# Expert loop's record load moved ahead of its scatter-add, and the second weighted values moved ahead of q's transposes

## Chip, cores and metric

One core of one Trainium2 chip runs the kernel. Times are device microseconds of one execution, from several runs of the same program. One further execution was recorded by the hardware profiler; all rows below are from it.

## What is computed

The reference is one decoder layer on x of shape (8, 256, 256), three parts one after the other, each with a residual:

```python
x = x + _L0_attn_ref(_layernorm(x), ...)     # retention: ((Q K^T) * decay) V, no softmax
x = x + _L0_xattn_ref(_layernorm(x), ctx, ctx, ...)   # 16 heads of 16, rotated q and k, causal softmax
x = x + _L0_ffn_ref(_layernorm(x), gate_w, w1, w3, w2)   # 8 experts, the 2 best of each token
return x
```

For a token, an expert gives (silu(t w1) * (t w3)) w2, and the two chosen experts' results are added with the softmax weights of the gate.

## The kernel before

It has two stages. In the **batch stage** the eight batches run through a software pipeline. `stages` (L245) calls each engine's `body(s1, s2, s3, s0)`: in one iteration, batch s1 does retention and the projections of its cross-attention, s2 (one batch older) its scores and softmax, s3 (two older) the output projection, the third layer norm and the choice of experts, and s0 the statistics of the batch to come. There are seven iterations in which both s1 and s2 exist. Each engine's body is an order written out by hand, and semaphores count batches; nothing is reordered at run time.

What is near the change in an iteration: `shifted_scores` u = 0 to 5 (PE, L805 and L810) write scores to PSUM, `exp` u (ACT, L506) takes their exponentials, and `mask` u (POOL, L336) zeroes the upper triangle. `weighted_values` g (PE, L825) multiplies the values by the masked exponentials of units 3g to 3g+2; `copy_out` (ACT, L492) brings its result, pv0 or pv1, to SBUF. For s1, q comes out of PE (L737), DVE rotates it (L1195 to L1199), ACT rounds it to f16 (`round_turned`, L517), DVE takes the remainder (L1205), PE transposes both (`split_pairs` qst0 and qst1, L774), and ACT copies them to QS (`copy_pairs`, L524). The next iteration's PE begins with the transposes of a context (L728) and `scores` 0 (L788), which waits for both QS copies. For s3, DVE's `records` waits for a place and a base of each expert, POOL scatters a record per token and expert to the DRAM tensor xs (L424), and PE ends an iteration by waiting for the base.

In the **expert loop** the records lie in xs sorted by expert, 128 rows to a slot; there are 39 slots. For slot sl, POOL loads the record tile from xs into one of three buffers xrec (`load_slot`, L444). PE transposes it (`x_rows`, L1003), ACT and DVE split it into a rounded part and a remainder (`round_x` L613, `rest_of_x` L1409 and L1410; the latter also copies token number and weight into one of six buffers meta). PE makes the two up products (L1021), ACT and DVE the hidden values (L621, L1419, L628, L1423), PE the down product (L1032), DVE scales it into yw (L1460), and POOL adds yw to the rows of the output in DRAM by an indirect DMA (L450). Within iteration sl the engines work on different slots: PE does the up products of sl+2, the transposes of sl+4 and the down product of sl. At each expert change ACT (L530) and DVE (L1277) also split the next expert's weights, which SP loads (L295, L299).

What sets the order on POOL is its program: `expert_step` waits for yw of slot sl, issues the add, waits until that add has landed, and only then loads slot sl+6 (LOOK = 6), for which it also waits until DVE's count xT_lo says that the buffer's previous record, slot sl+3, has been used. DVE in its own iteration sl does, in this order: the weights' remainders where an expert changes, the hidden values of sl+2, `rest_of_x` of sl+4, and yw of sl. At its start POOL fills constants, writes two halves of a padding tile to xs (L369) and then serves the layer norms (`deviation`, L376 and L378), the first of them for ln1 of batch 0.

Of the kernel before, what the change touches and what calls it, by code (L numbers as in the profile page):

```python
# [17 lines left out]
P = 128  # L18
# [24 lines left out]
XLEAD = 4  # L43
UP_PARTS = 2
PE_UNROLL = 3
LOOK = 6
# [51 lines left out]
def build(nc, x, ctx, pos, w_q, w_k, w_v, wq, wk, wv, wo, wo_b, gate_w, w1, w3, w2, out):  # L98
    xs = nc.dram_tensor("xs", (PADROW + P, REC), F32).ap()
    out_rows = out.rearrange("b t d -> (b t) d")  # L100

    with ExitStack() as stack:
# [223 lines left out]
        def _(pool):  # L326
# [43 lines left out]

            def deviation(name, bt, mv, var, out_):


                pool.wait_ge(S["consts"], 1)
                pool.wait_ge(S[name + "_ag"], bt.c)
                nc.gpsimd.tensor_scalar(var[:], mv[:, :, 1], EPS, None, ALU.add).then_inc(S[name + "_ve"], 1)  # L376
                pool.wait_ge(S[name + "_ve"], bt.c)
                nc.gpsimd.tensor_tensor(out_[:], var[:], power[:], ALU.pow).then_inc(S[name + "_rs"], 1)  # L378
# [67 lines left out]
            def expert_step(sl, made, read, k):  # L446
                pool.wait_ge(S["tab"], 1)

                pool.wait_ge(S["yw"], made)
                pool.indirect_dma_start(  # L450
                    out=out_rows, out_offset=bass.IndirectOffsetOnAxis(ap=meta[k % UNROLL][:, 0:1].bitcast(U32), axis=0),
                    in_=yw[k % UNROLL], in_offset=None, bounds_check=last_token, oob_is_err=False,
                    compute_op=ALU.add).then_inc(S["added"], 16)

                pool.wait_ge(S["added"], 16 * made)
                if k < UNROLL:

                    pool.wait_ge(S["xT_lo"], read)
                    load_slot(sl + LOOK, k + LOOK)
# [19 lines left out]
        def _(act):  # L479
# [57 lines left out]
            def body(s1, s2, s3, s0):  # L537
# [56 lines left out]
                if s2:  # L594
                    exp(s2, 4)
                if s1:
                    round_turned(s1, "q")
                if s2:
                    exp(s2, 5)
                if s2:  # L600
                    copy_out("pv0", s2, pv[0][:], 2 * T, "pv0_sb")
# [3 lines left out]
                if s2:  # L605
                    copy_out("pv1", s2, pv[1][:], 2 * T, "pv1_sb")
# [77 lines left out]
        def _(pe):  # L684
# [216 lines left out]
            def body(s1, s2, s3, s0):  # L901
# [78 lines left out]
                if s3:  # L980
                    places(s3)
                if s1:
# [3 lines left out]
                if s2:  # L986
                    weighted_values(s2, 1)
# [117 lines left out]
        def _(dve):  # L1105
# [338 lines left out]
            def expert_step(sl, k):  # L1444
# [9 lines left out]
                if k < SLOTS - XLEAD:  # L1454
                    rest_of_x(sl + XLEAD, k + XLEAD)

                dve.wait_ge(S["y_ps"], sl + 1)
                if k >= UNROLL:
                    dve.wait_ge(S["added"], 16 * (sl - UNROLL + 1))
# [42 lines left out]
```

## Time and profile before

| what | value |
|---|---|
| median of 3 runs | 719.25 us (716.34 to 721.15) |
| the profiled execution | 719.29 us |
| its span, first to last instruction | 717.7 us |
| mean granted TensorE clock | 0.949 of full speed |
| busy: PE, DVE, ACT, POOL | 86%, 59%, 40%, 31% of the span |

The batch stage takes the span up to about 343 us, the expert loop the rest from about 351 us. Busy shares are means over both. A row of a timeline begins with its start in us and its length in us; equal instructions are merged and counted with x; what stands in brackets is the idle time of that engine ahead of it and what ended it, where the profile can say so.

### The profile page before, as it was taken

How to read it: one execution, taken by the hardware profiler on the slowest of the kernel's cores; microseconds unless marked ns; L12 is line 12 of the kernel's file. 1: busy time of each engine (PE TensorE's matmuls, PEld its weight loads, DVE VectorE, ACT ScalarE, POOL GpSimd, SP SyncE). 2: the span in 40 equal slices, each digit the busy share in tenths (PEclk: the TensorE clock that was granted, in tenths of full speed). 3: DMA queues.
4: the chain of work that ended last, by engine and by line, in shares of the span. 5: the costliest groups of instructions: out<-in, count | busy, mean ns of one | idle time of the engine just before them, and what ended most of it. 6: DMA issues, size and time to landing. Idle time of an engine off the chain costs nothing.

```text
span 717.7 us, 19246 instructions
## 1 busy us (share of the span) xinstructions
PE 619.5 (86%) x7344; PEld 512.0 (71%) x7345; DVE 423.2 (59%) x817; ACT 288.8 (40%) x346; POOL 222.7 (31%) x268
## 2 busy tenths in 40 slices
PE   4779898989899989773288989989899999999993
PEld 3556666666666666442288979989898898999982
DVE  7376688777877887745434644636445364644340
ACT  2536545454545454342142524425243252522320
POOL 5021234343435343443302222322322323122222
PEclk9979999999999999976599999999999999999997
DMA  8301010101033000001423432524325243122110
GB/s 263 119 0 31 2 45 31 46 30 44 30 120 129 16 32 16 31 16 44 152 103 85 140 89 35 187 37 139 90 37 185 37 143 88 25 33 32 29 35 0
DMA packets 32217, 49.24 MB, mean 69 GB/s; under 512 B 4304, under 2 KB 25680, under 8 KB 32176
## 3 DMA queue, kind: packets, MB, share of 16 engines
q1 hardware_dynamic: 20192, 31.87, 13.1%
q0 software_dynamic: 9232, 14.19, 9.7%
q10 hardware_dynamic: 2752, 2.63, 1.1%
q8 instruction: 26, 0.43, 0.2%
q14 instruction: 15, 0.12, 0.1%
HBM read 36.93 MB, written 12.67 MB: 69 GB/s over the span
## 4 chain that ended last, share of the span: by engine, by line
PE 58%; DVE 12%; DMA 11%; issue 8%; ACT 5%; POOL 2%; DVEq 1%; POOLq 1%; ACTq 1%; SPq 0%
PE psum L1021 17%; PE psum L737 9%; PE psum L1032 9%; DMA out_dram<-x,meta 8%; PE psum L793 2%; DMA xrec<-xs 2%; PE psum L788 2%; PE psum L746 2%; PE psum L774 2%; PE psum L728 2%; PE psum L825 2%; PE psum L862 1%; ACT wsplit L530 1%; DVE split L1205 1%; ACT split L517 1%
## 5 line engine op out<-in xcount | busy, mean ns | idle before, releaser
L1021 PE MATMUL psum<-v,wsplit 128*128 128x128 f16 x2496 | 146.2, 221 | 2.6 <-issue 2.6
L1021 PEld LDWEIGHTS psum<-v,wsplit 128*128 128x128 f16 x2496 | 143.6, 99 | 4.1 <-issue 3.1
L1419 DVE TENSOR_TENSOR est<-psum,est 128x1024 f32<-128x1024 f32 x39 | 47.7, 1223 | 111.9 <-PE psum L1021 111.7
L450 POOL DMA_INDIRECT out_dram<-x,meta x39 | 70.7, 1813 | 111.7 <-DVE x L1460 98.2
L621 ACT ACTIVATE est<-psum 128x1024 f32<-128x1024 f32 x39 | 39.9, 1023 | 106.6 <-PE psum L1021 106.6
L1032 PE MATMUL psum<-wsplit,KS 128*128 128x256 f16 x624 | 74.0, 276 | 5.8 <-issue 2.8
L1021 PE MATMUL psum<-xn,wsplit 128*128 128x128 f16 x1248 | 71.8, 219 | 2.0 <-issue 1.9
L1021 PEld LDWEIGHTS psum<-xn,wsplit 128*128 128x128 f16 x1248 | 70.1, 98 | 4.3 <-issue 4.1
L1032 PEld LDWEIGHTS psum<-wsplit,KS 128*128 128x128 f16 x624 | 60.4, 99 | 16.6 <-issue 9.3
L444 POOL DMA_DIRECT2D xrec<-xs x41 | 23.6, 576 | 155.3 <-issue 151.7
L1277 DVE SCALAR_TENSOR_TENSOR wsplit<-raw_w,wsplit 128x2048 f32 (+1 forms) x24 | 54.4, 2291 | 23.9 <-ACT wsplit L530 19.4
L1218 DVE TENSOR_REDUCE m<-psum 128x4 bf16<-128x1024 f32 (+1 forms) x48 | 58.3, 1218 | 7.0 <-PE psum L793 6.9
L336 POOL TENSOR_SCALAR_AFFINE_SELECT wsplit<-wsplit 128x512 f32<-128x512 f32 (+1 forms) x48 | 39.7, 834 | 50.2 <-ACT wsplit L506 50.2
L506 ACT ACTIVATE wsplit<-psum 128x1024 f32<-128x1024 f32 x48 | 48.1, 1019 | 12.3 <-PE psum L810 11.4
L628 ACT ACTIVATE KS<-est 128x1024 f16<-128x1024 f32 x26 | 27.4, 1054 | 62.0 <-DVE est L1419 62.0
L530 ACT ACTIVATE wsplit<-raw_w 128x2048 f32 (+1 forms) x24 | 44.9, 1905 | 10.7 <-PE psum L1032 8.2
L1423 DVE TENSOR_TENSOR KS<-est,KS 128x1024 f16<-128x1024 f32 x26 | 31.8, 1224 | 23.6 <-ACT KS L628 23.6
L376 POOL TENSOR_SCALAR ve<-ag 128x2 f32<-128x2 f32 x24 | 7.2, 299 | 121.3 <-DVE ag L1177 121.3
L424 POOL DMA_INDIRECT xs<-rec,dest_i x32 | 33.3, 1042 | 22.0 <-DVE dest_i L1270 14.7
L1032 PE MATMUL psum<-wsplit,QS 128*128 128x256 f16 x312 | 37.9, 280 | 2.5 <-issue 1.2
L1032 PEld LDWEIGHTS psum<-wsplit,QS 128*128 128x128 f16 x312 | 30.7, 101 | 8.5 <-issue 4.1
L1003 PE MATMUL psum<-ident,xrec 128*128 128x128 f32 x80 | 16.6, 291 | 22.6 <-DMA xrec<-xs 20.9
(215 smaller groups left out, 982.8 us busy)
## 6 DMA issues: line engine op xcount, KB each, us to landing
raw_w<-in_L_ffn_w_dram SPq DMA_DIRECT2D x24, 1024.0 KB, 5.6
xrec<-xs POOLq DMA_DIRECT2D x42, 130.0 KB, 2.4
cin<-in_ctx_dram SPq DMA_DIRECT2D x8, 256.0 KB, 2.8
xin<-in_x_dram SPq DMA_DIRECT2D x8, 256.0 KB, 3.0
out_dram<-x ACTq DMA_DIRECT2D x8, 256.0 KB, 2.1
out_dram<-x,meta POOLq DMA_INDIRECT x39, 3.8
xs<-padrec ACTq DMA_DIRECT2D x4, 130.0 KB, 2.6
xs<-padrec SPq DMA_DIRECT2D x4, 130.0 KB, 2.9
```

The lines of the kernel that those rows point to most:

```text
L336: return nc.gpsimd.affine_select(out=t, in_=t, pattern=pattern, compare_op=op, fill=fill, base=base_, channel_multiplier=cm)
L424: pool.indirect_dma_start(out=xs, out_offset=bass.IndirectOffsetOnAxis(ap=dest_i[s3.par][:, col:col + 1], axis=0), in_=rec[c][s3.par][:, j ...
L450: pool.indirect_dma_start(out=out_rows, out_offset=bass.IndirectOffsetOnAxis(ap=meta[k % UNROLL][:, 0:1].bitcast(U32), axis=0), in_=yw[k % ...
L506: nc.scalar.activation(dst, src, ACT.Exp, scale=SCALE).then_inc(exp_ready[u], 1)
L530: nc.scalar.activation(dst, raw_w[:, at], ACT.Copy, scale=WSCALE).then_inc(S["up_hi" if part < UP_PARTS else "down_hi"], 1)
L621: nc.scalar.activation(su[:], ring[2 * k % TURNS][:, :], ACT.Silu, scale=1.0 / WSCALE).then_inc(S["su"], 1)
L737: last = nc.tensor.matmul(r[:, j * D:(j + 1) * D], lhs[:, k, j * P:(j + 1) * P], w[:, k, :], start=(k == 0), stop=(k == KB - 1))
L1021: last = nc.tensor.matmul(r[:, f * P:(f + 1) * P], w, rows_[:, kb, :], start=(kb == 0 and n == 0), stop=(kb == KB - 1 and n == 2))
L1032: last = nc.tensor.matmul(ring[3][:, BANK:BANK + D], rows_[:, f, :], w, start=(f == 0 and n == 0), stop=(f == FB - 1 and n == 2))
L1218: V.tensor_reduce(dst, place(f"s{u}", bt.par).rearrange("p (o i k) -> p o i k", o=2, k=nk), AX.X, ALU.max).then_inc(S["m"], 1)
L1277: V.scalar_tensor_tensor(lo, raw_w[:, at], WSCALE, hi, ALU.mult, ALU.subtract).then_inc(S["up_split" if part < UP_PARTS else "down_split"], 1)
L1419: V.tensor_tensor(h[:], ring[(2 * k + 1) % TURNS][:, :], su[:], ALU.mult).then_inc(S["h"], 1)
```

## The change

In the expert loop, POOL loads the record of slot sl+6 at the head of step sl, ahead of the wait for yw and the add, instead of behind the add's landing. As the add sl-2 may then still be reading the buffer meta that slot sl+4 is to fill, DVE waits for its landing ahead of `rest_of_x`. The counter "added" begins 32 higher: POOL issues two DMAs of one padding row each at its start that count on it (AHEAD = 2), to two rows by which xs is made longer, and the other waits on that counter are raised by as much. In the batch stage PE does `weighted_values` 1 ahead of q's `split_pairs`, and ACT does `exp` 5 ahead of rounding q and copies pv1 ahead of qst0 and qst1. No instruction of the batch stage is added or removed.

```diff
--- before.py
+++ after.py
@@ -43,6 +43,7 @@
 XLEAD = 4
 UP_PARTS = 2
 PE_UNROLL = 3
+AHEAD = UNROLL - XLEAD
 LOOK = 6
 XBUFS = 3
 LOOPED = (SLOTS - 1) // UNROLL * UNROLL
@@ -96,7 +97,7 @@
 
 
 def build(nc, x, ctx, pos, w_q, w_k, w_v, wq, wk, wv, wo, wo_b, gate_w, w1, w3, w2, out):
-    xs = nc.dram_tensor("xs", (PADROW + P, REC), F32).ap()
+    xs = nc.dram_tensor("xs", (PADROW + P + AHEAD, REC), F32).ap()
     out_rows = out.rearrange("b t d -> (b t) d")
 
     with ExitStack() as stack:
@@ -368,6 +369,9 @@
                 at = par * P // 2
                 pool.dma_start(xs[PADROW + at:PADROW + at + P // 2, :], padrec[at:at + P // 2, :]).then_inc(scattered[par], 16)
 
+            for at in range(AHEAD):
+                pool.dma_start(xs[PADROW + P + at:PADROW + P + at + 1, :], padrec[at:at + 1, :]).then_inc(S["added"], 16)
+
             def deviation(name, bt, mv, var, out_):
 
 
@@ -445,18 +449,19 @@
 
             def expert_step(sl, made, read, k):
                 pool.wait_ge(S["tab"], 1)
-
+                if k < UNROLL:
+
+                    pool.wait_ge(S["xT_lo"], read)
+                    load_slot(sl + LOOK, k + LOOK)
+
+                pool.wait_ge(S["consts"], 1)
                 pool.wait_ge(S["yw"], made)
                 pool.indirect_dma_start(
                     out=out_rows, out_offset=bass.IndirectOffsetOnAxis(ap=meta[k % UNROLL][:, 0:1].bitcast(U32), axis=0),
                     in_=yw[k % UNROLL], in_offset=None, bounds_check=last_token, oob_is_err=False,
                     compute_op=ALU.add).then_inc(S["added"], 16)
 
-                pool.wait_ge(S["added"], 16 * made)
-                if k < UNROLL:
-
-                    pool.wait_ge(S["xT_lo"], read)
-                    load_slot(sl + LOOK, k + LOOK)
+                pool.wait_ge(S["added"], 16 * made + 16 * AHEAD)
 
             for k in range(1, XBUFS):
                 load_slot(k, k)
@@ -593,17 +598,17 @@
                     nc.scalar.activation(ex[:], dl[:], ACT.Exp).then_inc(S["ex"], 1)
                 if s2:
                     exp(s2, 4)
+                if s2:
+                    exp(s2, 5)
                 if s1:
                     round_turned(s1, "q")
                 if s2:
-                    exp(s2, 5)
-                if s2:
                     copy_out("pv0", s2, pv[0][:], 2 * T, "pv0_sb")
+                if s2:
+                    copy_out("pv1", s2, pv[1][:], 2 * T, "pv1_sb")
                 if s1:
                     copy_pairs(s1, "qst0", QS)
                     copy_pairs(s1, "qst1", QS)
-                if s2:
-                    copy_out("pv1", s2, pv[1][:], 2 * T, "pv1_sb")
 
             stages(act, body)
 
@@ -979,12 +984,12 @@
                     weighted_values(s2, 0)
                 if s3:
                     places(s3)
+                if s2:
+                    weighted_values(s2, 1)
                 if s1:
                     pe.wait_ge(S["q_lo"], s1.c)
                     split_pairs("qst0", s1)
                     split_pairs("qst1", s1)
-                if s2:
-                    weighted_values(s2, 1)
                 if s3:
 
                     pe.wait_ge(S["base"], s3.c)
@@ -1452,11 +1457,13 @@
                         rest_of_up(first)
                     rest_of_hidden(sl + LAG, k + LAG)
                 if k < SLOTS - XLEAD:
+
+                    dve.wait_ge(S["added"], 16 * sl + 16)
                     rest_of_x(sl + XLEAD, k + XLEAD)
 
                 dve.wait_ge(S["y_ps"], sl + 1)
                 if k >= UNROLL:
-                    dve.wait_ge(S["added"], 16 * (sl - UNROLL + 1))
+                    dve.wait_ge(S["added"], 16 * (sl - UNROLL + 1 + AHEAD))
                 V.tensor_scalar(yw[k % UNROLL], ring[3][:, BANK:BANK + D], meta[k % UNROLL][:, 1:2].bitcast(F32),
                                 1.0 / (WSCALE * WSCALE), ALU.mult, ALU.mult).then_inc(S["yw"], 1)
```

## Rows read from the trace of the kernel before

**Rows 1.** Page, the chain that ended last: shares of the span by line
```profile
PE psum L1021 17%; PE psum L737 9%; PE psum L1032 9%; DMA out_dram<-x,meta 8%; PE psum L793 2%; DMA xrec<-xs 2%; PE psum L788 2%; PE psum L746 2%; PE psum L774 2%; PE psum L728 2%; PE psum L825 2%; PE psum L862 1%; ACT wsplit L530 1%; DVE split L1205 1%; ACT split L517 1%
```

**Rows 2.** Waits of PE, 364 to 718 us: engine, line, releaser, total, times, longest
```profile
PE psum L1003 <- DMA xrec<-xs: 7.4, 5, 1.8
```

**Rows 3.** Timeline of POOL around a late add: start, us, instruction
```profile
411.78 3.44 POOL L450 DMA_INDIRECT out_dram<-x,meta  x1 [0.30 <-issue]
...
421.59 0.59 POOL L444 DMA_DIRECT2D xrec<-xs  x1 [6.37 <-issue]
```

**Rows 4.** Timeline, expert loop: start, us, engine, line, operation [idle before <-releaser]
```profile
414.15 2.79 PE L1032 MATMUL psum<-wsplit,KS 128*128 128x256 f16 x24 [0.36 <-DVE wsplit L1277]
...
424.09 0.44 PE L1003 MATMUL psum<-ident,xrec 128*128 128x128 f32 x2 [1.79 <-DMA xrec<-xs]
...
424.83 4.46 PE L1032 MATMUL psum<-wsplit,QS 128*128 128x256 f16 x24 [0.31 <-issue]
...
425.82 0.16 DVE L1409 COPY meta<-xrec 128x2 int32<-128x2 int32 x1
...
434.71 2.78 PE L1032 MATMUL psum<-wsplit,KS 128*128 128x256 f16 x24
...
593.84 2.79 PE L1032 MATMUL psum<-wsplit,KS 128*128 128x256 f16 x24
...
603.96 2.79 PE L1032 MATMUL psum<-wsplit,KS 128*128 128x256 f16 x24 [0.35 <-issue]
...
612.23 2.79 PE L1032 MATMUL psum<-wsplit,QS 128*128 128x256 f16 x24
...
621.29 2.79 PE L1032 MATMUL psum<-wsplit,KS 128*128 128x256 f16 x24 [0.51 <-issue]
```

**Rows 5.** Windows: stretch, length, busy PE PEld DVE ACT POOL, clock, DMA, GB/s
```profile
424.00:430.00 6.00, 5.60 (x42) 4.29 (x43) 2.11 (x4) 0.95 (x2) 0.65 (x2) 0.72 0.28 45
```

**Rows 6.** Timeline, end of a batch iteration, 216 to 224 us
```profile
216.86 1.02 ACT L506 ACTIVATE wsplit<-psum 128x1024 f32<-128x1024 f32 x1 [1.46 <-PE psum L810]
...
218.32 1.06 ACT L517 ACTIVATE split<-turned 128x1024 f16<-128x1024 f32 x1 [0.44 <-DVE turned L1199]
...
220.42 1.17 POOL L336 TENSOR_SCALAR_AFFINE_SELECT wsplit<-wsplit 128x1024 f32<-128x1024 f32 x1 [1.64 <-ACT wsplit L506]
...
220.69 1.07 PE L774 MATMUL psum<-ident_h,split 128*128 128x128 f16 x16 [1.00 <-DVE split L1205]
...
221.84 1.51 PE L825 MATMUL psum<-wsplit,vone 128*32 128x256 f32 x32
...
223.41 0.60 ACT L492 ACTIVATE pv_s<-psum 128x512 f32<-128x512 f32 x1
...
223.87 0.40 PE L788 MATMUL psum<-KS,QS 64*128 64x128 f16 x8
```

**Rows 7.** Timeline, end of the iteration before that, 182 to 188 us
```profile
182.31 1.06 ACT L517 ACTIVATE split<-turned 128x1024 f16<-128x1024 f32 x1 [1.64 <-DVE turned L1199]
...
185.34 1.94 ACT L524 ACTIVATE QS<-psum 128x1024 f16<-128x1024 f16 x2 [0.57 <-PE psum L774]
...
187.90 0.40 PE L788 MATMUL psum<-KS,QS 64*128 64x128 f16 x8
```

**Rows 8.** Timeline, the start, 13 to 18 us
```profile
13.84 1.32 POOL L369 DMA_DIRECT2D xs<-padrec  x2
...
15.19 0.26 POOL L376 TENSOR_SCALAR ve<-ag 128x2 f32<-128x2 f32 x1
...
16.30 0.74 DVE L1185 TENSOR_SCALAR xn<-xin,ag,rs 128x256 f32<-128x256 f32 x2 [1.61 <-POOL rs L378]
...
17.62 0.60 PE L728 MATMUL psum<-ident,xn 128*128 128x128 f32 x4
```

**Rows 9.** Timeline, DVE beside POOL's mask, 175 to 177 us
```profile
175.63 1.23 POOL L336 TENSOR_SCALAR_AFFINE_SELECT wsplit<-wsplit 128x1024 f32<-128x1024 f32 x1 [0.28 <-ACT wsplit L506]
...
175.82 1.18 DVE L1238 TENSOR_TENSOR gt<-lg 128x128 f32<-128x128 f32 x1
```

More of the change, by code:

```diff
@@ L598, in body @@
                 if s2:
-                    exp(s2, 5)
+                    copy_out("pv0", s2, pv[0][:], 2 * T, "pv0_sb")
                 if s2:
-                    copy_out("pv0", s2, pv[0][:], 2 * T, "pv0_sb")
+                    copy_out("pv1", s2, pv[1][:], 2 * T, "pv1_sb")
                 if s1:
```

## Prediction

> **What bounds the kernel now.** I read the page's chain first. Its shares by line [rows 1] are mostly matmuls, as expected of a kernel whose TensorE is busy 86% of the span, but two entries are not compute: the scatter-adds into the output, and the loads of xrec. Their place is the expert loop, which starts near 364 us, so I asked for the waits of PE there [rows 2]: five times PE stood in front of a slot's transposes until xrec had landed, 7.4 us together. That is one stall per expert change, not a bandwidth limit.
>
> Why the record is late is seen on POOL [rows 3]. The add at 411.78 takes POOL 3.44 us instead of the usual 1.6, and its landing is only over when POOL goes on: the load of the next record is issued at 421.59, 9.8 us after the add. That load belongs to the transposes at 424.09 [rows 4]. In program order, load sl+6 stands behind add sl; so every late add makes one late load. What is to be seen in rows 4 is the length of a slot as PE shows it, from one down product to the next: 10.68 us for the first late load, 10.12 for the last, 8.27 and 9.06 for the two cycles behind it. All five late cycles last 10.68, 10.52, 10.54, 9.96 and 10.12 us; the first and the last are shown. The first has an aftermath too: its down product takes 4.46 us instead of 2.79, and the granted clock of that stretch is 0.72 [rows 5], so part of it ran at 1.2 GHz after PE had stood idle; its cycle is 9.88 us.
>
> The attention stage is bound otherwise: one chain, iteration by iteration, PE, then DVE's rotation of q, ACT's rounding, DVE's remainder, q's transposes, then the second weighted values, then the next batch [rows 6, 7].
>
> **The load ahead of the add.** POOL's order was add sl, wait, load sl+6, add sl+1; it becomes add sl, wait, load sl+7, add sl+1. POOL executes the same list in the loop, each place carrying the load of one slot later. So a record comes one slot earlier, about 8.3 us, and the stalls were at most 1.8 us [rows 2]. The xT_lo count that the load needs comes from DVE before the yw that the previous add waited for, so that wait is over already. All five stalls should go.
>
> What they are worth, three ways. The bare waits are 7.4 us: the lower bound. The six cycles above (five late, one at the low clock) sum to 61.70 us. If they became as short as 8.27 us, the good cycle behind the last [rows 4], that would give 61.70 - 49.62 = 12.1: the upper bound. Nearest to the truth is the average of the undisturbed cycles: from 434.71 to 621.29 there are 21 cycles, 186.58 us, four of them late with 41.14 us, so the other 17 average 8.56 us; some are longer because the weights' splitting holds PE up, and that will stay. 61.70 - 6 x 8.56 = **10.4 us**, which I take. It is more than the waits because PE's restart behind a stall costs about 0.5 us between transposes and down product, and because of the low clock.
>
> The change adds one wait to DVE: before slot sl+4's remainder it wants add sl-2 landed, since both use one meta buffer. Queued behind it on DVE is the slot's scaling to yw; for that wait POOL's next add and, one slot later, PE. I take it at nothing: at the worst place, the remainder starts at 425.82 [rows 4] and that add had let POOL go by 421.59 [rows 3]. Cover 4.2 us; an add later by more would stall DVE by the excess. The two one-row DMAs at POOL's start feed that counter in advance, so the first slots do not wait.
>
> **The start.** POOL issues two more DMAs behind the two at 13.84, and the first ln1 deviation, now at 15.19, stands behind them [rows 8]. The two take 1.32 us; two with one row each should take about as long (up to 1.3, not below 0.4). The first xn moves by that much; its transposes on PE now start at 17.62 [rows 8], at once behind the previous product, while xn ends at 16.30 + 0.74 = 17.04 [rows 8], so half is slack: **+0.6 us** (0 to 1.3) on a chain that has no other cover there.
>
> **The attention order.** Seven iterations have both a q and weighted values. On PE the second weighted values (1.44 us of pitch) go ahead of q's transposes, and on ACT the last exp and the copy pv1 go ahead of rounding q and of the copies qst. Two kinds alternate. In three of the seven [rows 7], ACT sits idle 1.64 us ahead of rounding q and the exp (1.02, as the one in rows 6) fits in. q's transposes stay where they are, the copies end at 185.34 + 1.94 = 187.28, and the next scores start 0.13 later instead of at 187.90: -0.5 each. They wait for the copies now, so of the 1.4 us taken off the end of the chain only 0.5 arrives.
>
> In the four others [rows 6] the gap ahead of rounding q is only 0.44 us, so rounding moves by about 0.5. The exp ends near 218.85; POOL's mask follows 0.14 later and takes 1.17, to 220.16; the weighted values run from 220.25 to 221.7, and q's transposes start then, not at 220.69. ACT copies pv1 first (1.57 behind the start of the weighted values, as now: 221.84 to 223.41), to 222.4, then both qst copies, 1.94, to 224.35. The next scores start near 224.45 instead of 223.87: +0.55 each. Sum: 4 x 0.55 - 3 x 0.5 = **+0.7 us**. Bounds: all seven like the good kind, -3.4; all seven like the bad, +3.9.
>
> A DVE operation of 128 elements with two SBUF inputs takes 1.18 us while POOL's mask runs, and ends with it [rows 9]. The Trainium skill (SBUF - State Buffer, "Who interferes with whom") says that whichever of POOL and such a DVE operation comes first holds the shared port until its end, the other waiting in full. By that rule the moved mask lets POOL's bias add run into DVE's records in the good kind, and PE waits for their base; the gain would be about 0.3 rather than 0.5 each, the sum +1.3 instead of +0.7, still inside the forecast's own range.
>
> **The sum.** -10.4 + 0.6 + 0.7 = -9.1 on the profiled execution's 719.29 us (span 717.7, and 1.6 around it), which is the median of the runs shown, 719.25: **710.2 us**.
>
> **The rivals.**
> *The restart stays.* DVE or ACT, in their weight splitting, set the cycle as soon as the load no longer does, and only the bare waits go: 719.3 - 7.4 + 1.3 = 713.2. For it: some undisturbed cycles are 9.06 us already. Against: in the late cycles neither engine has weights to split.
> *Attention gains as well.* Were the alternation of the two kinds broken, all seven would be good: 719.3 - 10.4 + 0.6 - 3.4 = 706.1. For it: start and loads shift every iteration against whatever sets the alternation. Against: the bad kind stood in all four places.
> *The load is late all the same*, because the late add shifts POOL by more than a slot: no loop gain, 719.3 + 1.3 = 720.6. Against: 8.3 us of lead for 1.8.
> *q's copies become the bound everywhere.* In each of seven iterations rounding waits for the whole exp (1.0) and the qst copies for that of pv1 (0.6): +11.2, with the start 11.8. It decides against the change as soon as the loop gives less than 11.8; with the bare waits 723.7, without any loop gain 731. For it: ACT stands between q and the next scores in both kinds. Against: the idle time on ACT in rows 6 and 7.
>
> **How the numbers follow.** Forecast 0.52 (own range 707 to 713), restart 0.22, attention 0.15, late load 0.07, copies 0.04. The three runs of before spread from 716.3 to 721.2, so a difference under 1% (712.1 and 726.4 here) can hardly be told from none. Faster by more: most of the forecast's case, the attention case, a little of the restart: 0.63. Within 1%: the rest of those, late load, half of the copies: 0.34. Slower: 0.03. The range goes from the attention case with the loop's upper bound (704.4, taken as 705) to 716.5, above the restart case with a bad attention stage.
>
> **What would show it.** Right: no wait of the transposes at L1003 on xrec in the loop but the first; late cycles near 8.5 us; no stretch at the low clock between 364 and 695; adds still late behind the splits. In the attention stage q's transposes directly behind the weighted values in some iterations, and the next scores waiting for ACT. Wrong: DVE idle ahead of L1409 with an add as releaser; new gaps of PE of a microsecond and more at the expert changes; iterations that last longer than 36.5 us.

## The result, and the profile after

The changed kernel takes 709.62 us (median of 4 runs, 708.21 to 710.95) against 718.83 us (4 runs) for the kernel before, on the same chip: a ratio of 0.9875, 95% interval 0.9849 to 0.9901, so 9.2 us faster. Its profiled execution took 708.62 us (span 707.1, mean granted clock 0.953). The forecast was 710.2. The sum comes out close, but two of its terms do not, as the profile shows at once; the line numbers after the change are higher by 1 to 9.

First the chain that ended last, which answers to [rows 1]:

```profile
PE psum L1026 30%; PE psum L1037 15%; PE psum L742 9%; PE psum L798 2%; PE psum L793 2%; PE psum L751 2%; PE psum L830 2%; ACT QS L529 2%; PE psum L733 2%; PE psum L1008 2%; PE psum L867 1%; PE psum L810 1%; PE psum L815 1%; PE psum L728 1%; ACT wsplit L511 1%
```

The adds (8% before) and the loads of xrec (2%) have left it, and the two matmul lines of the expert loop, now L1026 and L1037, have grown from 26% to 45%. New on it is ACT's copy of QS, L529. The waits of PE from 364 to 718 us (engine, line, releaser; total us, times, longest), to be held against [rows 2]:

```profile
PE psum L1026 <- issue: 4.5, 7, 1.5
PE psum L1037 <- DVE x L1467: 3.4, 2, 2.2
PE psum L1037 <- issue: 2.8, 7, 0.6
PE psum L1008 <- issue: 0.7, 1, 0.7
```

No transposes wait for xrec any more. Now the timeline around the first late add, which answers to [rows 3, 4]:

```profile
414.73 0.57 POOL L448 DMA_DIRECT2D xrec<-xs  x1 [3.88 <-issue]
...
414.97 2.29 DVE L1282 SCALAR_TENSOR_TENSOR wsplit<-raw_w,wsplit 128x2048 f32 x1 [2.20 <-ACT wsplit L535]
...
415.61 3.12 POOL L459 DMA_INDIRECT out_dram<-x,meta  x1 [0.30 <-issue]
...
416.87 0.39 PE L1008 MATMUL psum<-ident,xrec 128*128 128x128 f32 x2
417.09 2.78 PE L1037 MATMUL psum<-wsplit,KS 128*128 128x256 f16 x24
...
417.29 0.37 SPq L300 DMA_DIRECT2D raw_w<-in_L_ffn_w_dram  x1
...
424.75 0.57 POOL L448 DMA_DIRECT2D xrec<-xs  x1 [6.02 <-issue]
...
425.07 0.39 PE L1008 MATMUL psum<-ident,xrec 128*128 128x128 f32 x2
425.30 2.78 PE L1037 MATMUL psum<-wsplit,QS 128*128 128x256 f16 x24
```

This add is late as before: 3.12 us on POOL, the next load 9.1 us behind its start (four of the five adds still are). But the record of the transposes at 425.07 was loaded at 414.73, ahead of that add, and the cycle from 417.09 to 425.30 lasts 8.21 us where it lasted 10.68. (SP's load of the next expert's weights at 417.29 is taken up with e9.) The down product takes 2.78 us, not 4.46; the window that answers to [rows 5] (stretch, length, busy PE PEld DVE ACT POOL, clock, DMA, GB/s) shows the clock full:

```profile
424.00:430.00 6.00, 5.97 (x83) 5.44 (x80) 3.24 (x5) 1.33 (x2) 2.17 (x2) 1.00 0.27 45
```

How much the loop gained is read from its two ends. The timeline of PE before: the first up product, the first down product, the transposes of a cycle ahead of a late one, the 36th down product:

```profile
355.06 0.74 PE L1021 MATMUL psum<-v,wsplit 128*128 128x128 f16 x5
...
377.73 1.04 PE L1032 MATMUL psum<-wsplit,KS 128*128 128x256 f16 x8
...
413.38 0.41 PE L1003 MATMUL psum<-ident,xrec 128*128 128x128 f32 x2
...
687.81 0.93 PE L1032 MATMUL psum<-wsplit,QS 128*128 128x256 f16 x7
```

and the same three ends after:

```profile
358.36 0.85 PE L1026 MATMUL psum<-v,wsplit 128*128 128x128 f16 x6
...
381.06 1.15 PE L1037 MATMUL psum<-wsplit,KS 128*128 128x256 f16 x9
...
677.30 0.93 PE L1037 MATMUL psum<-wsplit,QS 128*128 128x256 f16 x7
```

From the first to the 36th down product it was 310.08 us and is 296.24: the loop gained 13.84. But the loop begins 3.30 us later: the batch stage lost that. Together with 0.06 at the ends, 10.6 us of span.

In the batch stage the waits of PE from 76 to 300 us have changed kind. After the change:

```profile
PE psum L793 <- ACT QS L529: 8.5, 7, 1.8
PE psum L830 <- POOL wsplit L337: 5.3, 7, 0.9
...
PE psum L779 <- DVE split L1210: 2.0, 1, 2.0
```

In the kernel before the chief entry was that of q's transposes on DVE's remainder, 10.9 us in seven waits. Now the scores that open an iteration wait for ACT's copies in all seven (8.5 us), the weighted values for POOL's mask in all seven (5.3), and the transposes for the remainder once (2.0): 15.8. Two ends of iterations show how. From the timeline, the one that ends at 118 us, then that at 226 us; the latter answers to [rows 6]:

```profile
110.36 1.09 POOL L337 TENSOR_SCALAR_AFFINE_SELECT wsplit<-wsplit 128x1024 f32<-128x1024 f32 x1 [0.28 <-ACT wsplit L511]
110.47 1.52 DVE L1204 TENSOR_TENSOR turned<-turned,rot 128x512 f32<-128x512 f32 x1
...
112.82 1.27 POOL L417 TENSOR_TENSOR x<-x,bias 128x512 f32<-128x512 f32 x1
...
113.11 2.06 DVE L1210 TENSOR_TENSOR split<-turned,split 128x1024 f16<-128x1024 f32 x1 [1.12 <-ACT split L522]
...
115.23 1.07 PE L779 MATMUL psum<-ident_h,split 128*128 128x128 f16 x16 [2.02 <-DVE split L1210]
115.89 1.94 ACT L529 ACTIVATE QS<-psum 128x1024 f16<-128x1024 f16 x2 [1.84 <-PE psum L779]
...
118.08 0.40 PE L793 MATMUL psum<-KS,QS 64*128 64x128 f16 x8 [1.05 <-ACT QS L529]
...
221.53 1.51 PE L830 MATMUL psum<-wsplit,vone 128*32 128x256 f32 x32 [0.94 <-POOL wsplit L337]
...
222.97 1.07 PE L779 MATMUL psum<-ident_h,split 128*128 128x128 f16 x16
...
223.63 1.94 ACT L529 ACTIVATE QS<-psum 128x1024 f16<-128x1024 f16 x2
...
225.82 0.40 PE L793 MATMUL psum<-KS,QS 64*128 64x128 f16 x8 [1.17 <-ACT QS L529]
```

Seen from the second: weighted values, transposes, copies and scores stand in one row, each waiting for the one ahead. Before, the weighted values lay beside the copies and the scores waited for nothing. In the first, two DVE operations came a little behind a POOL operation and ended long after their usual 0.69 and 1.22 us: the rotation's add took 1.52 us beside the mask that began 0.11 us ahead of it, the remainder 2.06 us beside the bias add that began 0.29 us ahead. That iteration, from scores to scores, lasts 37.24 us; before it lasted 35.89. The Trainium skill (SBUF — State Buffer, "Who interferes with whom") says that the first of the two holds the shared port for its whole instruction while the other waits. The trace agrees: 1.52 and 2.06 us put the ends 0.54 and 1.08 us behind those of POOL's operations, about 0.15 us less than the usual lengths.

The start, which answers to [rows 8]:

```profile
15.15 1.07 POOL L373 DMA_DIRECT2D xs<-padrec  x2
...
17.36 0.74 DVE L1190 TENSOR_SCALAR xn<-xin,ag,rs 128x256 f32<-128x256 f32 x2 [2.68 <-POOL rs L382]
...
18.16 0.66 PE L733 MATMUL psum<-ident,xn 128*128 128x128 f32 x4 [0.29 <-DVE xn L1190]
```

xn is 1.06 us later and its transposes 0.54 us. When the first scores start, 47.75 us, 0.30 us of that is left. The 3.30 us of the batch stage are then: 0.30 at the start, 1.13 in the seven iterations (first to eighth start of scores: 247.41 us before, 248.54 after), and 1.87 between the last of these and the first up product.

### The profile page after: what moved, and what is told of

It is laid out like the page before. It is cut to its first block, busy times and chain, and to the rows that moved or that the text cites. A ratio compares the mean times of both kernels' runs of the same rounds, so it can differ in the third digit from the quotient of the medians.

```text
span 707.1 us, 19286 instructions
## 1 busy us (share of the span) xinstructions
PE 612.7 (87%) x7344; PEld 510.5 (72%) x7345; DVE 419.3 (59%) x817; ACT 287.8 (41%) x346; POOL 225.9 (32%) x270
## 4 chain that ended last, share of the span: by engine, by line
PE 78%; DVE 7%; ACT 6%; issue 5%; POOL 3%; DMA 1%; DVEq 0%; ACTq 0%; POOLq 0%
PE psum L1026 30%; PE psum L1037 15%; PE psum L742 9%; PE psum L798 2%; PE psum L793 2%; PE psum L751 2%; PE psum L830 2%; ACT QS L529 2%; PE psum L733 2%; PE psum L1008 2%; PE psum L867 1%; PE psum L810 1%; PE psum L815 1%; PE psum L728 1%; ACT wsplit L511 1%
## 5 line engine op out<-in xcount | busy, mean ns | idle before, releaser
L1026 PE MATMUL psum<-v,wsplit 128*128 128x128 f16 x2496 | 146.2, 221 | 2.5 <-issue 2.5
L1026 PEld LDWEIGHTS psum<-v,wsplit 128*128 128x128 f16 x2496 | 143.6, 99 | 4.0 <-issue 3.0
L459 POOL DMA_INDIRECT out_dram<-x,meta x39 | 67.6, 1732 | 94.7 <-DVE x L1467 83.1
L1037 PE MATMUL psum<-wsplit,KS 128*128 128x256 f16 x624 | 73.7, 275 | 4.5 <-DVE x L1467 2.2
L1026 PE MATMUL psum<-xn,wsplit 128*128 128x128 f16 x1248 | 71.8, 219 | 2.0 <-issue 1.9
L1026 PEld LDWEIGHTS psum<-xn,wsplit 128*128 128x128 f16 x1248 | 70.0, 98 | 4.5 <-issue 4.4
L1037 PEld LDWEIGHTS psum<-wsplit,KS 128*128 128x128 f16 x624 | 60.9, 99 | 13.5 <-issue 6.3
L380 POOL TENSOR_SCALAR ve<-ag 128x2 f32<-128x2 f32 x24 | 9.6, 399 | 129.0 <-DVE ag L1182 129.0
L1037 PE MATMUL psum<-wsplit,QS 128*128 128x256 f16 x312 | 36.2, 273 | 1.8 <-DVE x L1467 1.2
L1037 PEld LDWEIGHTS psum<-wsplit,QS 128*128 128x128 f16 x312 | 30.1, 98 | 6.3 <-issue 2.8
L830 PE MATMUL psum<-wsplit,vone 128*32 128x128 f32 (+1 forms) x512 | 25.8, 344 | 9.4 <-POOL wsplit L337 5.3
```

The costliest lines, as they stand in the source:

```text
L459: pool.indirect_dma_start(out=out_rows, out_offset=bass.IndirectOffsetOnAxis(ap=meta[k % UNROLL][:, 0:1].bitcast(U32), axis=0), in_=yw[k % ...
L830: last = nc.tensor.matmul(r[o:o + QUAD, i * T + kb * P:(i + 1) * T], vone[bt.par][:, kb * H + 8 * g + hd, :], exps[:, e0:e0 + T - kb * P], ...
L1026: last = nc.tensor.matmul(r[:, f * P:(f + 1) * P], w, rows_[:, kb, :], start=(kb == 0 and n == 0), stop=(kb == KB - 1 and n == 2))
L1037: last = nc.tensor.matmul(ring[3][:, BANK:BANK + D], rows_[:, f, :], w, start=(f == 0 and n == 0), stop=(f == FB - 1 and n == 2))
```

## The experiments

Each is compared with the kernel before on the same chip (its medians there were 718.6 to 718.9 us). The times:

| run | what it has | median us (runs) | ratio, 95% interval |
|---|---|---|---|
| e1, e7 | loop half alone | 707.11 (6), 706.74 (6) | 0.9829 (0.9792 to 0.9867), 0.9846 (0.9809 to 0.9883) |
| e2 | batch order alone | 719.27 (12) | 1.0007 (0.9977 to 1.0037) |
| e6 | the whole change again | 709.17 (6) | 0.9883 (0.9844 to 0.9923) |
| e3 | whole, bias add last on POOL | 709.85 (6) | 0.9860 (0.9823 to 0.9897) |
| e4 | whole, DVE's new wait one slot tighter | 710.02 (6) | 0.9866 (0.9826 to 0.9906) |
| e5 | loop half, load ahead in even slots only | 708.63 (5) | 0.9868 (0.9824 to 0.9913) |
| e9 | loop half, load ahead in odd slots only | 708.43 (1) | - |
| e8, e12 | loop half, the two rows behind the first ln1 deviation | 705.26 (6), 706.50 (6) | 0.9824 (0.9786 to 0.9862), 0.9832 (0.9793 to 0.9870) |
| e10 | whole, the rows so moved | 709.31 (6) | 0.9877 (0.9842 to 0.9913) |
| e11 | as e10, with ACT's order of before | 725.21 (6) | 1.0106 (1.0066 to 1.0146) |

### Either half alone: e1, e2

e1 is the changed kernel with the batch orders of PE and ACT put back, e2 the kernel before with these orders alone. The edit of PE in e1 (ACT's goes back likewise):

```diff
+                if s1:
+                    pe.wait_ge(S["q_lo"], s1.c)
+                    split_pairs("qst0", s1)
+                    split_pairs("qst1", s1)
                 if s2:
                     weighted_values(s2, 1)
-                if s1:
-                    pe.wait_ge(S["q_lo"], s1.c)
-                    split_pairs("qst0", s1)
-                    split_pairs("qst1", s1)
```

> The loop half of the change alone; the batch stage's order is that of before. Theory A (the new order costs, through POOL's mask and bias add holding DVE's rotation and remainder of q): faster than the whole change by 2 to 3 us, near 707; the ratio to before near 0.983; the first up product of the loop near 355.6 us instead of 358.4; the slot cycles of the loop 14 us shorter in sum than before's. Rival B (both halves as predicted, +0.7 for the order, and the later start of the loop in the profiled execution is only the phase of the clock): within 1 us of the whole change, 709 to 710.

> The batch stage's new order alone, with the loop of before. Theory A: slower than before by 2 to 3 us, near 721.5; DVE's sum for the rotation 1.5 us in place of 0.7 and its remainder 2.1 in place of 1.2 in some iterations; five late records in the loop as before. Rival B: within 1 us of before.

The loop half alone takes 707.11 us, less than the whole change; the order alone 719.27, no gain (its interval runs from 1.7 us faster to 2.7 us slower). In e1's profile the loop is as short as after the whole change (296.44 us from the first to the 36th down product). e2 keeps the late loads, spread over seven waits, with one difference. Its waits of PE from 364 to 718 us, and the window with the transposes that its first late add delayed:

```profile
PE psum L1003 <- DMA xrec<-xs: 6.3, 7, 1.6
```

```profile
425.00:430.00 5.00, 4.30 (x46) 3.37 (x43) 2.76 (x4) 1.33 (x2) 1.53 (x1) 1.00 0.33 55
```

The clock is full where it was 0.72 in the profile before, and its loop takes 308.14 us, not 310.08. So the low clock behind the first stall is not part of every execution, and a gain read from one profile that has it is too large by up to 1.9 us.

### Whether the order costs: e6, e7, e10, e12

Pairs that differ by the batch order alone: e6, the change itself, against e7, which is e1 again; and e10 against e12, both with the two rows of the start moved.

> The whole change once more, beside the loop half alone on the same chip. Theory (the batch order is worth nothing beyond what the clock's stretches add or take by chance): 709 to 710, within 1.5 us of the loop half. Rival (the order costs about what the first profile showed, 2 to 3 us, as the masks meet the rotation adds): 2 to 3 us above the loop half, with intervals that part.

> The loop half alone (batch order of before), for the comparison with the whole change and with the padding DMAs moved. Theory: 707 to 708.5. Rival (the order costs 2 to 3 us): 706.5 to 707.5 with the whole change at 709.5 to 710.

> The whole change with the two one-row DMAs behind the first ln1 deviation: a third pair, with and without the batch order. Theory (the order costs 2 to 3 us): 707.5 to 709, 2 to 3 us above the loop half with the rows moved. Rival (the two pairs so far differed by chance): within 1 us of it.

> The loop half with the two rows moved, once more, as the other side of the pairs: 705 to 706.5. Were it above 707, the gain of moving the rows would have been chance.

With the order and without it: 709.17 and 706.74, 709.31 and 706.50, each pair on one chip, and from the first runs, measured apart, 709.62 and 707.11. The differences are 2.4, 2.8 and 2.5 us. The intervals of a single pair overlap, but three pairs in one direction and of one size do not look like chance: beside the loop half, the order costs about 2.5 us. Beside the old loop e2 shows only 0.6, with 2.5 just inside its interval. The waits of PE from 76 to 300 us in e7, the loop half, show the old chain:

```profile
PE psum L779 <- DVE split L1210: 11.0, 7, 2.4
```

against 8.6, 5.3 and 2.0 in e6 for the three entries shown of the changed kernel. That is 4.9 us more of waiting. From the first to the eighth start of scores e6 takes 248.39 us and e7 247.05, 1.3 us more. A part of the 4.9 is hidden in these two profiles by the clock: e7 shows it below full from 112 to 118 (0.72), 174 to 180 (0.72) and 244 to 250 us (0.81), e6 in these three windows only from 174 to 180 (0.78). Such stretches fall in other places in other kernels, so a pair of profiles does not price the order; the medians do.

### The port beside the bias add: e3

The bias add goes behind the scatter of the records, so that it no longer meets DVE's remainder of q.

```diff
-                if s1:
-                    pool.wait_ge(S["wload"], 80)
-                    pool.wait_ge(S["x1n"], s1.c)
-                    nc.gpsimd.tensor_tensor(x1[s1.par][:], x1[s1.par][:], bias[:].unsqueeze(1).broadcast_to([P, TB, D]),
-                                            ALU.add).then_inc(S["x1_bias"], 1)
...
+                if s1:
+                    pool.wait_ge(S["wload"], 80)
+                    pool.wait_ge(S["x1n"], s1.c)
+                    nc.gpsimd.tensor_tensor(x1[s1.par][:], x1[s1.par][:], bias[:].unsqueeze(1).broadcast_to([P, TB, D]),
+                                            ALU.add).then_inc(S["x1_bias"], 1)

             stages(pool, body)
```

> The whole change, with POOL's bias add to x1 moved behind the scatters, so that it no longer runs beside DVE's remainder of q. Theory A: the remainder takes 1.2 to 1.3 us in all seven iterations; the loop starts about 1 us earlier than in the whole change, time near 708.6. Rival B: no change, 709.6. What speaks against A in advance: only one of the seven remainders is as long as 2.1 us in the profiled execution, so the gain may be no more than 0.8.

709.85 us, no gain. The remainders of q are all 1.23 to 1.32 us now, as meant. But five rotation adds of later iterations took 1.08 to 1.43 us in place of 0.69, and the time from the first to the eighth start of scores was 251.2 us (with three stretches of low clock in it). The contention moved to another pair of operations. The collision is real, with its place and size in the rows above, but taking one of its partners away does not remove it.

### DVE's new wait: e4

The wait asks for the add of the slot just before, not for that of two slots before.

```diff
-                    dve.wait_ge(S["added"], 16 * sl + 16)
+                    dve.wait_ge(S["added"], 16 * sl + 32)
                     rest_of_x(sl + XLEAD, k + XLEAD)
```

> The whole change, with the new wait of DVE tightened by one slot: ahead of the remainder of slot sl+4 it wants add sl-1 landed, not add sl-2. If the cover of the new wait is the 4 us that I worked out, this has none at a late add: DVE stands about 3 us at each of five expert changes, with an add as releaser, and the time rises by 3 to 12 us. If the wait is free because DVE is never near it, or because the adds land long before, nothing changes.

710.02 us, the time of the whole change. Neither way came as expected: the wait does bite, as in the first, but the time does not rise, as in the second. DVE's waits from 364 to 700 us and the longest of them on the timeline:

```profile
DVE meta L1414 <- DMA out_dram<-x,meta: 19.3, 13, 2.9
```

```profile
425.22 0.17 DVE L1414 COPY meta<-xrec 128x2 int32<-128x2 int32 x1 [2.93 <-DMA out_dram<-x,meta]
```

DVE stood 19.3 us in 13 places, and the loop stayed at 296.47 us. PE wants that slot's remainder only two slots later. So the wait as the change has it, which shows no row at all, has its own cover of a slot and another 3 us behind it.

### Which loads are late, and why: e5, e9

In e5 the load stands ahead of the add in even slots and behind the landing in odd ones; e9 is the reverse (the batch order is that of before in both). The edit is shortened; `load` waits for xT_lo and issues the DMA of `load_slot`.

```diff
 def expert_step(sl, made, read, k):
     pool.wait_ge(S["tab"], 1)
+    if k < UNROLL:
+        row = pool.value_load(tab_row[0:1, bass.ds(sl + LOOK, 1)], min_val=0, max_val=PADROW)
+    if k < UNROLL and k % 2 == 0:       # e9: == 1
+        load()
-    if k < UNROLL:
-        pool.wait_ge(S["xT_lo"], read)
-        load_slot(sl + LOOK, k + LOOK)
...
     pool.wait_ge(S["added"], 16 * made + 16 * AHEAD)
+    if k < UNROLL and k % 2 == 1:       # e9: == 0
+        load()
```

> Batch order of before; the load stands ahead of the add in the even slots only and behind the add's landing in the odd ones. The late adds of before are those of slots 3, 8, 13, 18 and 23. Theory (each late add makes one late load, nothing else): the long cycles of the adds 3, 13 and 23 stay (9.9 to 10.7 us), those of 8 and 18 become 8.2 to 8.4; the cycle ahead of the fourth, whose load stands behind an odd add, stays at 8.7 since its record comes just in time, while those ahead of the first and third become 8.21. First to 36th down product: the loop half's 296.4 + 3 x 2.0 + 0.5 = 302.9, up to 1.7 more where the low clock follows a stall; time 707.1 + 6.5 to 8.2 = 713.6 to 715.3. Rival one (the cycles ahead are long because of the weights' splitting, and what changed them is something else): the cycle ahead of the fourth is 8.21 as with the whole change, sum 302.4. Rival two (the stall is POOL's queue as a whole, which any load taken out of it shortens): all five long cycles go or all five shrink alike, time 707 to 709.

One long cycle stayed (10.21 us), not three: that of add 13. PE waited for xrec once, 1.1 us; the loop took 297.89 us and the time was 708.63. The cycle ahead of the fourth place, whose load still stood behind an odd add, became 8.21 and not 8.7: that load was issued 3.40 us ahead of the transposes, where it had been 2.53 before. The forecast had taken from the kernel before which adds are late. The timeline shows that this had changed:

```profile
410.70 1.60 POOL L464 DMA_INDIRECT out_dram<-x,meta  x1 [3.90 <-issue]
...
410.86 2.29 DVE L1289 SCALAR_TENSOR_TENSOR wsplit<-raw_w,wsplit 128x2048 f32 x1 [2.19 <-ACT wsplit L542]
```

Add 3 has no load just ahead of it on POOL; it begins 0.16 us ahead of DVE's remainder of the weights and takes 1.60 us. In the kernel before it began 0.32 us behind the start of the remainder (411.46) and took 3.44. Putting all adds of the kernels so far side by side gave a new theory: an add that begins inside the 2.29 us remainder ends some 1.46 us behind its end (1.46 or 1.47 in all five cases of the kernel before), any other takes 1.6 us. It stands in the expectation of e9, where the odd adds have two loads ahead of them and the even ones none:

> Batch order of before; the load ahead of the add in the odd slots, behind the add's landing in the even ones. Theory: an add becomes late (2.5 to 3.7 us on POOL instead of 1.6, landing some 3 us later) exactly when its issue begins while DVE is in its 2.29 us weight remainder; it then ends about 1.46 us behind the remainder's end; and only a load that stands behind a late add makes PE wait. Now the odd adds have two loads ahead of them and the even ones none. Adds 3 and 13 begin inside the remainder and are late, but their loads are ahead: no long cycle there. Adds 8 and 18 have no load ahead of them any more and come about 1.3 us earlier against the remainder than with the load ahead in the even slots: add 8, which was 0.76 us behind the remainder's start, comes ahead of it and takes 1.6 us; add 18, 1.74 us behind it, stays inside and makes the one long cycle, 9.9 to 10.3 us. One wait of the transposes on xrec near 1 us, first to 36th down product 296.4 + 1.5 = 297.9, time near 708. Rival (lateness follows the slot, that is the expert change, and the order on POOL doesn't matter): adds 8 and 18 both late and both with a long cycle, sum near 300, time 710 to 711.

```profile
455.74 1.59 POOL L464 DMA_INDIRECT out_dram<-x,meta  x1 [3.72 <-issue]
...
456.32 2.29 DVE L1289 SCALAR_TENSOR_TENSOR wsplit<-raw_w,wsplit 128x2048 f32 x1 [2.28 <-ACT wsplit L542]
...
540.47 2.29 DVE L1289 SCALAR_TENSOR_TENSOR wsplit<-raw_w,wsplit 128x2048 f32 x1 [2.40 <-ACT wsplit L542]
...
540.90 3.32 POOL L464 DMA_INDIRECT out_dram<-x,meta  x1 [4.75 <-issue]
549.47 0.61 POOL L457 DMA_DIRECT2D xrec<-xs  x1 [5.25 <-DMA out_dram<-x,meta]
...
551.90 0.44 PE L1015 MATMUL psum<-ident,xrec 128*128 128x128 f32 x2 [1.17 <-DMA xrec<-xs]
```

It came, but for the length of the long cycle: add 8 ahead of the remainder and 1.59 us long; add 18 inside it, late, with the only wait on xrec (1.17 us) and the only long cycle of the five places (9.77 us, where 9.9 to 10.3 was expected); adds 3 and 13 late (2.50 and 2.85 us) but harmless; the loop 298.12 us against 297.9 expected, the time 708.43 in a single run.

The theory misses one link, though. A late add is late twice: in its issue, which the remainder holds, and in its landing. When the remainder ends, SP issues the load of the next expert's weights, 1 MB (417.29 in the changed kernel), and the add's transfer runs beside it: from the end of the add's issue to the next load it is 5.6 to 7.2 us there, against 3.0 to 3.9 us behind most other adds. The remainder beside add 27 is the last and has no such load behind it. In e2, which has the loop of before:

```profile
627.51 2.29 DVE L1277 SCALAR_TENSOR_TENSOR wsplit<-raw_w,wsplit 128x2048 f32 x1 [2.50 <-ACT wsplit L530]
627.65 3.62 POOL L450 DMA_INDIRECT out_dram<-x,meta  x1 [0.30 <-issue]
...
634.71 0.59 POOL L444 DMA_DIRECT2D xrec<-xs  x1 [3.44 <-DVE x L1460]
```

This add is held like the others, 3.62 us, but the next load follows its end by 3.44 us, PE does not wait for that record, and its cycle lasts 8.21 us. In seven more traces add 27 is held (3.02 to 3.71 us) and the next instruction follows by 3.1 to 3.6 us. So a held issue alone makes no long cycle. The chain is: DVE's split of the weights, an add that begins inside it, a landing beside the weights' load that comes late, and the record's load that stands behind that landing. The change cuts the last link and leaves the rest. That the weights' load is what delays the landing is read from these traces; no run moved that load.

### The two rows of the start: e8 (and e12 above)

```diff
-            for at in range(AHEAD):
-                pool.dma_start(xs[PADROW + P + at:PADROW + P + at + 1, :], padrec[at:at + 1, :]).then_inc(S["added"], 16)
...
                 if s1 and s1.first:
                     deviation("ln1", s1, ag[s1.par], ve[s1.par], rs[s1.par])
+                    for at in range(AHEAD):
+                        pool.dma_start(xs[PADROW + P + at:PADROW + P + at + 1, :], padrec[at:at + 1, :]).then_inc(S["added"], 16)
```

> The loop half, with the two one-row DMAs of POOL's start behind the first ln1 deviation instead of ahead of it. Theory (the 0.55 us that the start loses is swallowed by 73 us): xn of batch 0 comes as early as before, 16.3 us, and the time is that of the loop half alone within 0.6 us. Rival (the start's 0.6 us arrives at the end as forecast): 0.6 us below the loop half. A third way (the delay shifts where the clock falls): a change of either sign above 1 us.

xn starts at 16.30 us again, as before the change. The times, 705.26 and 706.50 us, stand 1.5 and 0.2 us below e7's, with intervals that overlap widely; with the order of the whole change (e10 against e6) nothing shows. Whether the start's half microsecond arrives at the end is not settled. The loop half in this form has the lowest medians measured, and in any form (705 to 707) it beats both the kernel before and the whole change.

### PE's part of the order alone: e11

PE has the new order, ACT that of before.

> Of the batch order PE's part alone (second weighted values ahead of q's transposes), ACT's order of before, the two rows moved. If ACT's part is what costs (rounding q behind the last exp, the copies of q behind pv1): 705 to 706.5, as the loop half with the rows moved, or below it. If PE's part costs (q's transposes wait for the mask and the weighted values): 707.5 to 709 and more, since the copies of q then also wait in ACT's queue.

725.21 us: the second way, but 18.7 above e12, far beyond its 707.5 to 709. From the timeline:

```profile
112.68 1.01 ACT L510 ACTIVATE wsplit<-psum 128x1024 f32<-128x1024 f32 x1
...
113.81 1.17 POOL L337 TENSOR_SCALAR_AFFINE_SELECT wsplit<-wsplit 128x1024 f32<-128x1024 f32 x1 [3.21 <-ACT wsplit L510]
...
115.23 1.58 PE L829 MATMUL psum<-wsplit,vone 128*32 128x256 f32 x32 [3.58 <-POOL wsplit L337]
```

ACT rounds q ahead of the last exp, so that the exp begins behind it, the mask behind the exp, the weighted values behind the mask, and only then come q's transposes, on PE, although q was ready at 114.0 us. PE waits 20.1 us for the mask in seven places. The two hand-written orders are one edit: PE's is only bearable with ACT's. That prices what ACT's half brings within the pair, some 16 us, none of it against the kernel before.

## Why the prediction was right, and where its terms were wrong

**The time** is right by 0.6 us, but by luck, as two errors cancel: by the medians the loop and the start gave 11.5 to 11.9 us where 9.8 was forecast, and the batch order took 2.5 where 0.7 was.

**The loop.** The mechanism was as forecast: adds late behind the splits, no wait on xrec, the restart gone with the wait (its rival, 713.2 us, is out: e1). One part was missing, the weights' load: "every late add makes one late load" does not hold without it (add 27 of e2). The size was off. The term was -10.4 us; the profile has -13.84, the medians of the loop half -11.5 to -11.9 (the start's share included). The six cycles, 61.70 us, became 49.62 (8.20 to 8.40 each): -12.08, the upper bound to the hundredth. Of this, 1.48 us is the cycle at the low clock (9.88 to 8.40), which e2 did not have. The mean of the undisturbed cycles, 8.56, was the wrong stand-in, as it contains the long cycles that go to the weights or to a record only just in time, and those are other slots. The latter were the second miss: four cycles directly ahead of late ones and one three places behind the last (8.78, 8.69, 8.73, 8.80, 8.46 us) became 8.21, 8.21, 8.21, 8.63 and 8.21, -1.99 us; the remaining cycles lost 0.23. I had put them down to the weights' splitting. The load of the first of these, in the kernel before:

```profile
410.91 0.57 POOL L444 DMA_DIRECT2D xrec<-xs  x1 [3.55 <-issue]
```

It was issued 2.47 us ahead of its transposes at 413.38, which show no wait; yet the down product follows only 0.36 us behind them at 414.15 [rows 4], and the releaser that the row names, the weight remainder, ended 0.40 us earlier (411.46 + 2.29 = 413.75). After the change transposes and down product follow without a gap (416.87, 417.09), although that remainder, 414.97 + 2.29 = 417.26, ends later still. That a record which arrives just in time costs PE its lead is read from this. Other traces bear it out by degrees. At the first, second and third of these places, where no wait shows, leads of 2.42 to 2.53 us go with cycles of 8.69 to 8.78 us (before, e2), one of 2.72 us with 8.42 (e2), and those of 3.06 us and more with 8.21 to 8.28 (e5, e9). No run varied that arrival alone.

**DVE's wait** at nothing: right, with more cover than was given for it (e4).

**The start** at +0.6: 0.54 at the transposes, 0.30 at the first scores, at the end not to be told from nothing.

**The batch order** at +0.7: the step that failed. The seven iterations of the profile show +1.13, near it, but not by the forecast's parts, and the medians say +2.5. Four iterations were to lose 0.55 and three to gain 0.5. From scores to scores, with the traces paired so that the clock was alike in both (full throughout in 2, 5, 6 and 7 and but for 0.1 us in 3; one low stretch in 4; low at the start of 1), in us:

| iteration | 1 | 2 | 3 | 4 | 5 | 6 | 7 |
|---|---|---|---|---|---|---|---|
| old order | 32.19 (e7) | 35.89 (before) | 35.91 (e12) | 36.00 (e7) | 35.59 (e7) | 35.48 (before) | 34.16 (e7) |
| new order | 32.84 (e6) | 37.24 | 35.57 | 36.66 | 35.51 | 35.40 | 35.07 |
| difference | +0.65 | +1.35 | -0.34 | +0.66 | -0.08 | -0.08 | +0.91 |

In iterations 1, 4 and 7 of the changed kernel ACT has no idle time ahead of rounding q, which starts behind the whole exp: the bad kind, but dearer than 0.55. Iterations 3, 5 and 6 (0.63 to 0.67 us idle) gain 0.34 at most. The gain of 0.5 was worked out from copies that end sooner, with the scores 0.13 us behind them; the distance is 0.25 us, and the scores wait for the copies in every iteration, since the weighted values now stand in the row ahead of the transposes, where they had lain beside the copies. The rival of q's copies had this wait, but at 11.2 us. The loss of the second iteration goes with the port: 0.83 us on the rotation's add and 0.84 on the remainder. The forecast weighed that rule of the Trainium skill for the records, at +1.3 in all, and passed it over; it fell on q's own chain instead, in one iteration. Nor is the alternation of the kinds fixed: e7, with the old order, has the small gap ahead of rounding q (0.43 to 0.56 us) in iterations 1, 4, 6 and 7.

The differences add up to +3.1 us, so these iterations can hold the whole 2.5 of the medians. That sum is an estimate from several traces; between e6 and e7 as they stand it is 1.3, because e7's second iteration (37.29 us) and its sixth (35.84) contain a low stretch that e6's do not.

**Not in the sum:** 1.87 us between the last scores and the first up product. The profile before took 60.20 us there; e7, with the same order, 62.36, the changed kernel 62.07. From 318 to 324 us the clock was 0.87 before, 0.59 and 0.60 in the other two. Over all traces the old order has 60.20 to 62.36 us there and the new one 61.23 to 62.07 (e11, with half of it, apart), so the change does not show.

Of the marks named ahead, "iterations that last longer than 36.5 us" came true (37.24 and 36.66) and belongs to the term that failed; but it does not tell the two orders apart, as e7 has 37.29 with the old one.

## What to carry to other kernels

When a wait goes, price the cycles that carried it by the best cycle of the same loop, not by a mean over cycles with other troubles, and look at the cycles beside them: a transfer that lands just in time shows no wait and still costs. A load that stands behind an add's landing in a queue inherits everything that delays the add; putting it ahead costs a deeper buffer or one more wait, and that wait is free if what it guards is needed slots later. An edit that shortens one engine's order by lengthening a chain over four engines has to be priced over all iterations by timed pairs: one profile swings by more than such an edit is worth, and changes that ride on a large gain should be timed without it.

## What the runs showed of the hardware that was not expected

An indirect DMA issued on POOL waits for DVE's remainder of the weights, which has two inputs in SBUF, when that has begun. In the 14 traces 75 adds began inside a remainder: 70 took 1.66 to 3.71 us and ended 1.45 to 1.53 us behind it; the other five began within 0.04 us of its start and took 1.59 us. An operation with one of its inputs in PSUM did not hold them: the 123 adds that began inside DVE's est<-psum,est took 1.57 to 1.66 us. The reverse does not hold: where the add began 0.16 us ahead (e5), the remainder still took 2.29 us, though the add went on for 1.44 us beside it. For POOL's mask both orders count: behind it the rotation's add took 1.52 us, and in the changed kernel a mask that began 0.19 us behind such an add took 1.46 us instead of 1.09. The rule that the first one holds the port until its end, from the section of the Trainium skill named above, fits these and the late add; it does not fit the remainder of e5, and there the measurement decides. The landing of a held add came late only where a load of weights had been issued just ahead of it (5.6 to 7.2 us to the next load in the changed kernel), and not at add 27 (3.1 to 3.6 us in eight traces).
